# A macaron block with sparse attention: 812 identity transposes on TensorE and a new order of parts

### Which function is being tuned?

```python
x = x + 0.5 * ffn(layernorm(x))      # silu(x Wg) * (x Wu) times Wd, 384 hidden, int weights / 127
x = x + attn(layernorm(x))
x = x + 0.5 * ffn(layernorm(x))

def attn(x):                         # 8 heads; keys of 32 latent + 32 rotary features
    c_kv = x @ W_dkv
    s_i  = relu(einsum('bthd,bsd->bths', (x @ idx_wq).reshape(B, L, 4, 64), x @ idx_wk))
    I    = einsum('bths,h->bts', s_i, idx_w)         # local window of 64: +inf, future: -inf
    idx  = top_k(I, 96)                              # 64 of them are the local window
    key, value = (c_kv @ W_uk)[idx], (c_kv @ W_uv)[idx]
    scores = (q_c . key + q_r . rotated((x @ W_kr)[idx])) * scale
    return softmax(scores) . value @ W_out
```

### What does the change do?

A new part "warm" stands at 105 places of TensorE's order. Each of its places issues a given number of transposes (1 to 40; 812 in all) of the 128x128 f32 identity into a PSUM bank, whose content is not read before it is overwritten. They wait for nothing, beyond the arrival of the identity at the first place. `own_bank` finds, from the order, a bank that TensorE holds at that point. Apart from this, the order of the parts of TensorE, ScalarE, VectorE and SyncE is another; the parts themselves, GpSimd's order, the buffers and the semaphores are as before.

```diff
 TIMETABLE = {
     "PE": {
-        "ffn_w": [(0,)],
-        "norm1": [(1, 6, 15, 22, 35, 55, 79, 144, 176, 213, 243, 286, 317, 354, 391, 426)],
-        "latent": [(3,)],
-        "mix": [(105, 163, 198, 230, 258, 301, 334, 377, 405, 444, 465, 483, 508, 524, 543, 557)],
-        "hid2": [(146, 177, 214, 245, 278, 319, 352, 393, 427, 462, 477, 505, 519, 540, 554, 560)],
...
+        "warm": [(0, 7, 10, 13, 15, 25, 27, 29, 32, 38, 41, 43, 46, 50, 52, 55, 59, 74, 76, 79, 95, 97, 99, 101, 103, 122, 124, 126, 128, 130,
...
+                  626, 631, 636, 640, 642, 648, 650, 652, 654, 658, 660, 662, 664)],
+        "latent": [(1,)],
+        "ffn_w": [(2,)],
+        "norm1": [(4, 8, 16, 33, 47, 69, 142, 199, 226, 255, 292, 342, 381, 432, 473, 518)],
+        "mix": [(172, 211, 244, 269, 312, 361, 402, 445, 490, 531, 562, 579, 598, 614, 638, 659)],
+        "hid2": [(197, 228, 256, 293, 343, 383, 430, 474, 519, 557, 576, 596, 611, 629, 656, 665)],
...
+WARM = (40, 24, 2, 11, 3, 18, 10, 7, 2, 3, 7, 2, 4, 12, 9, 3, 6, 5, 10, 10, 9, 4, 12, 13, 4, 1, 4, 2, 6, 6, 3, 4, 1, 15, 6, 15, 7, 6,
...
+        8, 5, 4, 2, 14, 1, 29)
 LAG2 = 6
...
+def own_bank(place):
+
+    keys, scored, turned, valued, normed, hidden = 0, 0, 0, 0, 0, 0
+    at = sorted((p, part, n, d) for part, rows in TIMETABLE["PE"].items() for d, row in enumerate(rows)
+                for n, p in enumerate(row) if p < place)
+    for _, part, n, d in at:
+        if part in ("key", "hot"):
+            keys += 1
+        elif part == "score":
+            scored = TK["key", n, d] + 1
+        elif part == "turn":
+            turned += 1
+        elif part == "value":
+            valued = n * ND + d + 1
...
+        normed += part in ("norm1", "norm2")
+        hidden += part in ("hid1", "hid2")
+    own = 0 < normed == hidden
+    assert own or valued == turned or scored == keys
+    return "f1" if own else "tp" if valued == turned else "tk"
...
+            def keep_clock(n):
+
+                if n == 0:
+                    pe.wait_ge(ident_in, 16)
+                unread = {"f1": ps_f1, "tp": ps_tp, "tk": ps_tk}[own_bank(TIMETABLE["PE"]["warm"][0][n])][:, 0:P]
+                for _ in range(WARM[n]):
+                    nc.tensor.transpose(unread, ident, ident)
+
-            run_parts("PE", {"norm1": turned("1"), ...
+            run_parts("PE", {"warm": keep_clock, "norm1": turned("1"), ...
```

More of the change, by code:

```diff
@@ L123 @@
     "PE": {
-        "ffn_w": [(0,)],
-        "norm1": [(1, 6, 15, 22, 35, 55, 79, 144, 176, 213, 243, 286, 317, 354, 391, 426)],
-        "gate1": [(2, 9, 19, 26, 37, 67, 84, 151, 185, 216, 247, 291, 321, 357, 397, 430)],
-        "latent": [(3,)],
[L128 to L132, removed]
[4 rows of a table removed]
@@ L137 @@
[L137 to L142, removed]
@@ L143 @@
-        "key": [(46, 75, 106, 134, 168, 200, 231, 275, 312, 356, 382, 415, 447, 485, 503, 528),
[3 rows of a table removed]
-        "score": [(49, 89, 120, 154, 186, 220, 254, 287, 324, 359, 403, 433, 463, 494, 518, 537),
[3 rows of a table removed]
-        "turn": [(62, 95, 129, 161, 195, 228, 260, 302, 331, 372, 408, 442, 472, 501, 523, 542),
[3 rows of a table removed]
-        "value": [(68, 104, 135, 165, 202, 235, 267, 304, 340, 376, 413, 448, 478, 504, 525, 544),
[3 rows of a table removed]
-        "mix": [(105, 163, 198, 230, 258, 301, 334, 377, 405, 444, 465, 483, 508, 524, 543, 557)],
[3 rows of a table removed]
+        "warm": [(0, 7, 10, 13, 15, 25, 27, 29, 32, 38, 41, 43, 46, 50, 52, 55, 59, 74, 76, 79, 95, 97, 99, 101, 103, 122, 124, 126, 128, 130, 136, 139, 148, 166, 169, 171, 173, 175, 178, 180, 191, 208, 210, 215, 217, 247, 251, 262, 274, 277, 288, 303, 305, 309, 320, 331, 338, 352, 366, 369, 379, 404, 406, 408, 412, 423, 438, 447, 451, 453, 464, 467, 480, 486, 489, 491, 493, 497, 499, 506, 511, 528, 530, 536, 547, 565, 567, 573, 592, 594, 617, 624, 626, 631, 636, 640, 642, 648, 650, 652, 654, 658, 660, 662, 664)],
@@ new lines @@
+        "latent": [(1,)],
+        "ffn_w": [(2,)],
+        "products": [(3,)],
+        "norm1": [(4, 8, 16, 33, 47, 69, 142, 199, 226, 255, 292, 342, 381, 432, 473, 518)],
+        "gate1": [(5, 11, 22, 36, 56, 105, 152, 202, 231, 259, 297, 345, 387, 437, 477, 524)],
+        "fold": [(6,)],
+        "hid1": [(9, 18, 34, 48, 71, 119, 164, 209, 239, 266, 308, 357, 398, 443, 482, 529)],
+        "normm": [(12, 31, 54, 77, 107, 140, 181, 216, 261, 304, 340, 368, 411, 456, 501, 535)],
+        "proj": [(14, 35, 57, 80, 109, 150, 189, 230, 270, 310, 344, 386, 425, 465, 509, 548)],
[4 rows of a table added]
@@ new lines @@
+        "keysT": [(23, 45, 68, 89, 118, 162, 204, 241, 290, 329, 358, 399, 436, 483, 520, 558)],
+        "query": [(24, 44, 66, 88, 117, 163, 200, 242, 291, 326, 356, 396, 435, 475, 523, 560)],
+        "cwin": [(26, 49, 72, 98, 144, 182, 224, 263, 298, 334, 376, 418, 459, 500, 543, 583)],
+        "queryT0": [(28, 51, 75, 100, 137, 170, 213, 254, 299, 336, 363, 405, 448, 495, 532, 582)],
+        "queryT1": [(30, 53, 78, 102, 146, 186, 225, 267, 307, 339, 380, 420, 461, 503, 545, 590)],
+        "hot": [(58, 63, 93, 104, 131, 362, 364, 400, 403, 409, 441, 442, 481)],
@@ L163 @@
+        "key": [(65, 108, 133, 165, 206, 246, 286, 325, 375, 413, 444, 484, 527, 566, 597, 616),
[3 rows of a table added]
+        "score": [(67, 116, 149, 190, 229, 268, 302, 341, 385, 424, 466, 507, 546, 581, 608, 632),
[3 rows of a table added]
+        "turn": [(86, 127, 161, 201, 245, 282, 315, 353, 395, 440, 485, 521, 556, 589, 613, 639),
[3 rows of a table added]
+        "value": [(90, 132, 168, 207, 250, 285, 319, 359, 397, 446, 488, 526, 561, 591, 615, 641),
[3 rows of a table added]
+        "mix": [(172, 211, 244, 269, 312, 361, 402, 445, 490, 531, 562, 579, 598, 614, 638, 659)],
[3 rows of a table added]
     },
@@ L164 @@
     "ACT": {
-        "stat1": [(0, 7, 9, 11, 25, 40, 59, 86, 139, 173, 209, 247, 277, 328, 360, 413)],
+        "stat1": [(0, 3, 7, 12, 21, 42, 63, 153, 188, 200, 211, 248, 294, 334, 380, 452)],
         "sines": [(1,)],
-        "ffn_w": [(2,)],
[3 rows of a table removed]
[L171 to L178, removed]
[3 rows of a table removed]
-        "query": [(24, 45, 67, 95, 123, 158, 190, 227, 269, 309, 338, 377, 414, 457, 491, 539)],
-        "keysT": [(26, 46, 66, 98, 134, 163, 203, 240, 281, 311, 352, 393, 431, 469, 502, 535)],
@@ L184 @@
[L184 to L188, removed]
[3 rows of a table removed]
-        "score": [(65, 110, 144, 179, 214, 252, 289, 325, 364, 406, 451, 483, 513, 543, 569, 589),
[3 rows of a table removed]
@@ L196 @@
-        "weigh": [(75, 112, 146, 182, 216, 256, 294, 331, 370, 408, 452, 485, 514, 545, 570, 590),
[3 rows of a table removed]
-        "turn": [(83, 116, 152, 187, 224, 261, 296, 340, 374, 417, 453, 489, 521, 550, 572, 591),
[3 rows of a table removed]
-        "mix": [(133, 192, 228, 264, 295, 341, 376, 420, 456, 496, 515, 534, 559, 575, 594, 606)],
[3 rows of a table removed]
+        "latent": [(2,)],
+        "ffn_w": [(4,)],
+        "norm1": [(5, 11, 18, 34, 47, 68, 134, 180, 209, 236, 274, 318, 359, 409, 444, 486)],
+        "products": [(6,)],
+        "gate1": [(8, 14, 26, 39, 52, 98, 138, 184, 214, 239, 278, 323, 366, 411, 448, 489)],
@@ new lines @@
+        "fold": [(9,)],
+        "act1": [(10, 16, 29, 44, 60, 106, 142, 189, 216, 243, 281, 329, 370, 415, 451, 492)],
+        "statm": [(13, 25, 36, 56, 95, 121, 158, 191, 238, 252, 291, 343, 383, 424, 462, 494)],
+        "normm": [(15, 33, 51, 72, 99, 126, 162, 195, 247, 284, 319, 348, 387, 428, 469, 501)],
+        "proj": [(17, 35, 53, 75, 102, 136, 170, 213, 253, 289, 322, 363, 401, 436, 475, 511)],
+        "index0": [(19, 38, 55, 77, 104, 139, 173, 215, 258, 292, 324, 365, 403, 438, 478, 513)],
@@ new lines @@
+        "krow": [(20, 37, 54, 78, 107, 145, 183, 223, 256, 293, 333, 374, 407, 450, 483, 519)],
[3 rows of a table added]
+        "query": [(27, 45, 65, 85, 111, 150, 182, 224, 273, 306, 336, 377, 410, 447, 488, 525)],
+        "keysT": [(28, 46, 66, 90, 127, 160, 202, 240, 277, 310, 352, 390, 427, 463, 504, 535)],
+        "cwin": [(30, 48, 69, 91, 130, 164, 204, 246, 283, 313, 356, 394, 432, 465, 506, 546)],
+        "queryT0": [(31, 49, 71, 92, 124, 155, 193, 235, 280, 314, 340, 382, 420, 461, 495, 543)],
+        "queryT1": [(32, 50, 73, 93, 132, 167, 207, 250, 286, 317, 360, 397, 434, 468, 508, 554)],
@@ new lines @@
+        "hot": [(57, 61, 89, 96, 119, 339, 341, 379, 381, 386, 416, 417, 455)],
+        "key": [(64, 105, 122, 156, 196, 233, 276, 309, 353, 389, 425, 459, 498, 531, 557, 577),
[3 rows of a table added]
+        "score": [(74, 113, 140, 177, 212, 251, 285, 321, 364, 404, 442, 473, 516, 545, 569, 589),
[3 rows of a table added]
+        "weigh": [(76, 115, 146, 179, 219, 260, 290, 328, 369, 412, 454, 484, 518, 547, 570, 590),
[3 rows of a table added]
+        "turn": [(83, 116, 152, 187, 226, 264, 295, 331, 372, 414, 457, 487, 522, 549, 572, 593),
[3 rows of a table added]
```

(51 more changed lines are left out.)

### What does the profiler show before the change?

One profiled execution on the slowest core, in us unless ns is written; L12 is line 12 of the kernel. 1 busy time (PEld: TensorE's weight loads), 2 busy tenths in 40 slices (PEclk: granted clock), 3 DMA queues, 4 the chain that ended last, 5 costly groups with the idle time before them and its releaser, 6 DMA issues. The chain is left out here.

```text
span 659.9 us, 18504 instructions
## 1 busy us (share of the span) xinstructions
PE 498.4 (76%) x6864; PEld 366.0 (55%) x6864; DVE 494.1 (75%) x1639; ACT 435.5 (66%) x1370; POOL 368.5 (56%) x380
## 2 busy tenths in 40 slices
PE   2886768687769697787888878888878589678863
PEld 1565537465456473565666647566565375456653
DVE  3248799998886959878688978897986966864442
ACT  3347657867757485687878676848667387486761
POOL 0000177777777777777724170777777777337700
PEclk9976878996958679797979798989987789678986
DMA  9011223111111111131304012211111111001100
GB/s 176 17 35 49 69 49 92 28 30 27 29 32 27 27 31 29 28 65 34 93 16 148 7 28 75 94 28 33 27 32 26 29 32 33 16 15 32 29 8 8
DMA packets 32808, 27.83 MB, mean 42 GB/s; under 512 B 16592, under 2 KB 22352, under 8 KB 32720
## 3 DMA queue, kind: packets, MB, share of 16 engines
q0 software_dynamic: 12032, 12.34, 9.4%
q1 hardware_dynamic: 18336, 12.80, 7.3%
q10 hardware_dynamic: 2352, 1.51, 1.1%
HBM read 24.93 MB, written 1.69 MB: 40 GB/s over the span
## 5 line engine op out<-in xcount | busy, mean ns | idle before, releaser
L583 POOL DMA_INDIRECT gath<-key_table,idxT x376 | 368.3, 980 | 257.4 <-issue 146.5
L1230 PE MATMUL ps_i<-kiT,qiT 128*128 128x512 f32 (+5 forms) x192 | 75.0, 511 | 11.7 <-ACT kiT L685 7.6
L780 ACT ACTIVATE pr<-sm,nmx 128x208 f32<-128x208 f32 x128 | 58.9, 462 | 25.5 <-DVE nmx L1088 24.8
L789 ACT ACTIVATE pr<-pr,rden 128x208 f32<-128x208 f32 x128 | 52.6, 459 | 17.9 <-DVE rden L1098 17.5
L1283 PE MATMUL ps_tk<-cst,gath 128*128 128x128 f32 x256 | 50.4, 331 | 11.3 <-ACT kT L761 10.5
L743 ACT COPY qT<-ps_i 64x256 f32<-64x256 f32 x128 | 46.7, 365 | 17.2 <-PE ps_i L1255 16.0
L1230 PEld LDWEIGHTS ps_i<-kiT,qiT 128*128 128x128 f32 x192 | 32.1, 201 | 41.8 <-ACT pos_s L702 17.5
L1316 PE MATMUL ps_ss<-keysT,qT 64*128 64x80 f32 x256 | 33.5, 341 | 21.5 <-DVE oT L1106 20.1
L702 ACT ACTIVATE pos_s<-ps_i 128x512 f32<-128x512 f32 (+5 forms) x96 | 41.6, 453 | 11.6 <-PE ps_i L1230 10.9
L1333 PE MATMUL ps_tp<-cst,pr 128*128 128x128 f32 x128 | 39.1, 326 | 12.9 <-ACT pr L789 12.7
L761 ACT COPY kT<-ps_tk 128x512 f32<-128x512 f32 x64 | 37.3, 583 | 16.8 <-PE ps_ss L1321 11.6
(11 more groups left out here) (155 smaller groups left out, 1245.8 us busy)
## 6 DMA issues: line engine op xcount, KB each, us to landing
early<-picks_scratch SPq DMA_DIRECT2D x8, 1024.0 KB
gath<-key_table,idxT POOLq DMA_INDIRECT x376, 2.5
gath<-key_table SPq DMA_DIRECT2D x8, 128.0 KB, 3.3
out<-xs SPq DMA_DIRECT2D x64, 16.0 KB
cst<-in_shape_constants ACTq DMA_DIRECT2D x1, 596.0 KB, 4.9
xs<-in_L_attn_x SPq DMA_DIRECT2D x4, 128.0 KB, 7.6
key_table<-rows SPq DMA_DIRECT2D x16, 32.0 KB
xs<-in_L_attn_x SPq DMA_DIRECT2D x4, 112.0 KB, 7.2
```

The lines of the kernel that those rows point to most:

```text
L583: pool.indirect_dma_start(gath[:, n % RING, slot(g), :], None, table[0:(n + 1) * P, :], bass.IndirectOffsetOnAxis(ap=idxT[:, n % RING, g:g ...
L780: last = nc.scalar.activation(pr[:, k % 2, q, :], sm[:, k % 2, q, :], ACT.Exp, bias=nmx[:, k % 2, q:q + 1], scale=-1.0, accum_out=den[:, k ...
L789: last = nc.scalar.activation(pr[:, k % 2, q, :], pr[:, k % 2, q, :], ACT.Copy, scale=rden[:, k % 2, q:q + 1])
L1230: nc.tensor.matmul(ps_i[1 - e][:, 0:w], qiT[:, h, :], kiT[:, b, a:a + w], start=True, stop=True).then_inc(R["iscore"], 1)
```

### What were the times without the change?

| | |
|---|---|
| median of 3 runs | 660.66 us (657.44 to 661.26) |
| profiled execution | 661.67 us, span in the profile 659.9 us |
| granted clock of TensorE, mean over the span | 0.847 of full |
| busy, TensorE (PE) | 498.4 us, 76% |
| busy, VectorE (DVE) | 494.1 us, 75% |
| busy, ScalarE (ACT) | 435.5 us, 66% |
| busy, GpSimd (POOL) | 368.5 us, 56% |

### What was predicted before the run?

No engine was full: TensorE and VectorE wait for each other in a fixed order, with TensorE's clock at 0.847. From 660.66 us, 25 us off gave 636 us, the other terms cancelling; range 606 to 666 us.

### Faster or slower?

Change in run time: -4.2%.

The kernel with the change takes 631.43 us (median of 4 runs, 629.46 to 632.6) against 659.05 us before: a ratio of the means of 0.9577, 95% interval 0.953 to 0.9624, so 4.2% faster. In the profiled executions the mean granted clock rose from 0.847 to 0.939 (0.939 to 0.956 over the four runs).

What follows compares the result with a forecast made beforehand.

Steps and rivals of the forecast that it cites:

- The clock is what the transposes act on: TensorE's mean clock of 0.847 would rise near 0.95, recovering some 50 us of TensorE's time.
- 812 transposes cost 128 us: On TensorE, the added transposes were priced at 812 x 0.158 = 128 us at full clock.
- The 158 ns of the estimate: Time of one key transpose on TensorE at full clock, used to price each of the 812.
- Half of the gain lies on the path: Of TensorE's 50 us, half shortens the kernel, 25 us, as the chain also runs through VectorE, ScalarE and the gathers.
- What the transposes in front of ready parts take back and what the new order is worth cancel: Delay from transposes before ready TensorE parts and the new order's unpriced worth were let cancel.
- The strongest way to slower: Waits lie elsewhere; 64 us of transposes on the path against 38 us regained, about 687 us; slower: 0.19.

### Why was the prediction right, and which of its terms were not?

The forecast was 636 us from 660.66 before, and the kernel takes 631.43, ratio 0.9577. **The main cause is shown: the transposes stand in waits that TensorE had anyway, and hold its clock up through them. With the new order and no transposes the kernel takes 651.08 us at a clock of 0.847; with them it runs at 0.939 and takes 2.6% less. The other 1.6% is the new order itself, at the old clock.** Point by point:

- *The clock is what the transposes act on, and it would rise to about 0.95.* Right: 0.939. The forecast put TensorE's gain at 50 us of its other work. Against the same order without transposes the records of that work shrank by 46.1 us (489.0 to 442.9). The time that it spent at half clock fell from 155.6 to 61.5 us, and half of that, 47.0 us, is what the clock alone should save.
- *812 transposes cost 128 us.* They are 115.0 us busy, 142 ns each, and 14.1 us of that overlap a neighbour's record. The 158 ns of the estimate came from groups of four; in a group of 15 one starts every 0.11 us.
- *Half of the gain lies on the path: 25 us.* The transposes' net worth is about 17 us (spans 648.2 and 630.8). There is no fixed share: the transposes add 115.0 - 14.1 = 100.9 us of busy time, 72.2 us of idle time went for it, and with 46.1 us of faster work 17.4 us are left. Halving the TensorE time saved does not hold this balance, as the misplaced transposes show: 34.1 and 42.3 us of faster work there, and a slower kernel.
- *What the transposes in front of ready parts take back and what the new order is worth cancel.* Taken by their terms, this step and the 25 us failed. The order alone brings 1.6%, 11.7 us between the profiled spans (659.9 and 648.2), and few transposes stand in front of ready parts: 26 of 812, by the idle times of the new order without transposes. So the 25 us was some 8 too much for the transposes and the zero some 12 too little for the order. The two errors nearly made up for each other, and that the total came within 5 us is in part luck.
- *The strongest way to slower: the waits lie elsewhere, 687 us.* This is a real mechanism, and the change avoids it by its placing. With the same groups moved by 2.1 parts on average, beside the waits, the kernel takes 678.0 us, 2.6% over the kernel before, at a clock of 0.914. With the same 812 in the old order, where 613 of them met no wait, it takes 672.06 us.
- *Is it the new order that makes room for the transposes?* No: the old order with 667 of them at its own waits takes 645.95 us, 2.2% less than without. What the new order has of its own is the 1.6%.

The Trainium skill, page "TensorE: Matmul & The Clock Gate", section "What's actually happening", says that the throttled clock is the default and that activity releases it. The traces agree: the transposes add only activity, and with all 812 of them the clock rose from 0.847 to between 0.914 and 0.939, wherever they stood. What this rule of the Trainium skill doesn't give is the time, which fell by 2.6% or rose by 4.3% (from 0.9836 to 1.026) in one and the same order.

What stays open: which waits the new order shortens by itself. With the order alone the last gather begins at 604.4 us where it began at 625.2, GpSimd's idle time between gathers fell from 146.5 to 129.6 us and TensorE's wait for VectorE's `nmx` from 18.6 to 6.7 us; but TensorE's idle time in all hardly moved, from 161.5 to 159.2 us, and no run isolated a part of the order.

### What carries over to other kernels?

A mean clock well below 1 beside many waits of one or two microseconds can be worth filling, but price the fill by the idle time it displaces and not by the clock: find the part ahead of which the engine idles in the trace, and keep each group shorter than that wait (0.9 of it brought 2.2% in the old order). Groups two parts off still held the clock at 0.914, against 0.847 without any, and cost more than they brought. Half of the transposes, 427, brought nearly all of the gain (0.9598 for 0.9577), which suggests that too little is the safer side; and where an order and a filler change together, run each alone, because their shares can hide each other's errors.

### What did the runs show of the hardware that was not expected?

Most of the clock's rise from 0.847 came wherever the filler stood: 0.939 in the waits (0.939 to 0.956 over the runs), 0.918 and 0.914 away from them (0.908 to 0.921), 0.920 with half of it. Time and clock were ordered differently: at 0.914 the kernel took 678.0 us, at 0.847 in the same order 651.08 us.

More activity did not give a higher clock everywhere. From 17 to 50 us the kernel after, with 31.3 of 33 us busy, was granted 0.69, where the kernel before had 0.90 with 28.6 us busy. The first line is of the kernel before, the second of the one after:

```profile
17.00:50.00 33.00, 28.62 (x169) 19.30 (x169) 12.40 (x46) 14.48 (x50) 0.00 (x0) 0.90 0.12 23
```

```profile
17.00:50.00 33.00, 31.29 (x214) 23.44 (x215) 9.90 (x38) 14.19 (x48) 0.00 (x0) 0.69 0.05 10
```

A busy share at half clock is inflated by the clock itself, so the two shares don't compare as work. The trace of the kernel after tells what TensorE did there: 40 transposes from 4.8 to 12.3 us, then a wait of 4.84 us for a weight to arrive; the clock was at its lower level from 17.6 us on, and at full again from 38.0 us, while a group of 24 transposes ran. Whether that wait set it is not shown.
